# First self attention of a two-layer decoder: when pieces of the split weights are stored, where VectorE makes its low halves, and when experts' weights are copied

## The edit

SyncE issues the loads of x, Wo and its bias after the twelve stores and after the waits for their landing. VectorE moves a block out of PSUM first and then makes the low part of the block before it; the split of piece g + 4 follows in block g, from block 1 on. GpSimd copies five pairs of experts' weights in each batch, each when a given tile of scores has had its maximum taken (tiles 6, 11, 16, 21 and 26), and then writes a quarter of the zeros, ahead of that batch's reciprocal deviation; the semaphore of the zeros counts four DMAs.

```diff
@@ -152,6 +152,7 @@
     PARTS = 2 * KD
     PIECES, PIECE_SLOTS = 3 * KD, 5
     NEXT_X = TILES + 6
+    PACK_FROM, PACK_EVERY = 6, 5
     Q0, SC = NT, TILES + 2 * NT
     TA, TV, MM = TILES // 2, TILES // 2, 3 * KD + 2 * GROUPS + NT
     with ExitStack() as ctx:
@@ -224,9 +225,6 @@
             sp.dma_start(wk[:], chunked(Wk)).then_inc(w_k, 16)
             sp.dma_start(wv[:], chunked(Wv)).then_inc(w_v, 16)
             sp.dma_start(bv_row[:], bv.partition_broadcast(P)).then_inc(w_v, 16)
-            sp.dma_start(m.x_tok[:], x.rearrange("b (j p) d -> p (b j) d", p=P)).then_inc(x_tok_loaded, 16)
-            sp.dma_start(wo[:], chunked(Wo)).then_inc(w_out, 16)
-            sp.dma_start(bo_row[:], bo.partition_broadcast(P)).then_inc(w_out, 16)
             next_out = a["L1_attn_Wo"].rearrange("(g h p) n -> g p h n", h=2, p=P)
 
             def load_out(b):
@@ -268,6 +266,9 @@
                   .then_inc(s.piece_out[p % PIECE_SLOTS], 16)
             for i in range(PIECE_SLOTS):
                 sp.wait_ge(s.piece_out[i], held(i) * 16)
+            sp.dma_start(m.x_tok[:], x.rearrange("b (j p) d -> p (b j) d", p=P)).then_inc(x_tok_loaded, 16)
+            sp.dma_start(wo[:], chunked(Wo)).then_inc(w_out, 16)
+            sp.dma_start(bo_row[:], bo.partition_broadcast(P)).then_inc(w_out, 16)
             next_pieces(0)
             between(0)
             with sp.Fori(1, B - 1) as b:
@@ -465,15 +466,16 @@
                    .then_inc(s.piece_in[p % PIECE_SLOTS], 16)
 
             def batch(b, last_one, first_one=False):
+                def low_parts(g):
+                    dve.wait_ge(s.high_ready, b * PARTS + g + 1)
+                    for u in range(2):
+                        rows, head = slice(u * HD, (u + 1) * HD), 2 * (g % KD) + u
+                        to, part = (q_parts[HD:P, head, :], high[rows, g % 2, :]) if g < KD else (k_low[0:HD, head, :], k_high[rows, head, :])
+                        last = dve.tensor_tensor(to, whole[rows, g % 2, :], part.bitcast(F32), ALU.subtract)
+                    last.then_inc(s.low_done, 1)
+
                 for g in range(3 * KD):
                     c = g % KD
-                    if 1 <= g <= PARTS:
-                        dve.wait_ge(s.high_ready, b * PARTS + g)
-                        for u in range(2):
-                            rows, head = slice(u * HD, (u + 1) * HD), 2 * ((g - 1) % KD) + u
-                            to, part = (q_parts[HD:P, head, :], high[rows, (g - 1) % 2, :]) if g <= KD else (k_low[0:HD, head, :], k_high[rows, head, :])
-                            last = dve.tensor_tensor(to, whole[rows, (g - 1) % 2, :], part.bitcast(F32), ALU.subtract)
-                        last.then_inc(s.low_done, 1)
                     dve.drain()
                     if c == 0:
                         dve.wait_ge((w_q, w_k, w_v)[g // KD], 32)
@@ -489,8 +491,10 @@
                         dve.drain().then_inc(s.whole_ready, 1)
                     else:
                         dve.tensor_tensor(v_rows[:, c, :], mm[g % 2], bv_row[:], ALU.add).then_inc(s.mm.free, 1)
-                    if first_one and g + PIECE_SLOTS < PIECES:
-                        low_piece(g + PIECE_SLOTS)
+                    if 1 <= g <= PARTS:
+                        low_parts(g - 1)
+                    if first_one and 1 <= g <= PIECES - PIECE_SLOTS:
+                        low_piece(g + PIECE_SLOTS - 1)
                 for i in range(TILES + FEATS_LAG + 1):
                     if i == NEXT_X + NT - 1 and not last_one:
                         low_x(b + 1)
@@ -569,15 +573,20 @@
             pool.tensor_copy(wo_high[:], wo[:]).then_inc(s.wo_high_made, 1)
             pool.wait_ge(s.wo_high_made, 1)
             pool.tensor_tensor(wo_low[:], wo[:], wo_high[:].bitcast(F32), ALU.subtract).then_inc(s.wo_split, 1)
-            layernorm_rstd(pool, st, 0, m, s)
-            pack_experts(pool, packed, a)
             pool.memset(zeros[:], 0.0).then_inc(s.zeros_made, 1)
             pool.wait_ge(s.zeros_made, 1)
-            pool.dma_start(packed.sorted.rearrange("(p t) (u d) -> p (t u) d", p=P, u=2), zeros[:].unsqueeze(1).to_broadcast([P, 2 * packed.sorted_tiles, LATENT // 2])) \
-                .then_inc(packed.cleared, 16)
-            with pool.Fori(1, B) as b:
+            sorted_parts = packed.sorted.rearrange("(p t) (u d) -> p (t u) d", p=P, u=2)
+            part = 2 * packed.sorted_tiles // B
+            chosen = [(e, n) for e in range(EXPERTS) for n in range(PAIRS[e])]
+            each = len(chosen) // B
+            for b in range(B):
+                for i, (e, n) in enumerate(chosen[b * each:(b + 1) * each]):
+                    pool.wait_ge(s.max_ready, b * TILES + PACK_FROM + i * PACK_EVERY)
+                    pack_pair(pool, packed, a, e, n)
+                pool.dma_start(sorted_parts[:, b * part:(b + 1) * part], zeros[:].unsqueeze(1).to_broadcast([P, part, LATENT // 2])) \
+                    .then_inc(packed.cleared, 16)
                 layernorm_rstd(pool, st, b, m, s)
-            pool.wait_ge(packed.cleared, 16)
+            pool.wait_ge(packed.cleared, B * 16)
 
 
 def numbered(keys):
@@ -876,18 +885,16 @@
 ITEM_LOADS = 3 * sum(PAIRS) * 16
 
 
-def pack_experts(pool, packed, a):
-
-    for e in range(EXPERTS):
-        for n in range(PAIRS[e]):
-            to, at = packed.items[PAIR0[e] + n], slice(n * 2 * P, (n + 1) * 2 * P)
-            half = KL * LATENT
-            pool.dma_start(to[:, 0:half].rearrange("p (k n) -> p k n", k=KL), chunked(a[f"L0_ffn_e{e}_w1"][:, at])) \
-                .then_inc(packed.items_in, 16)
-            pool.dma_start(to[:, half:2 * half].rearrange("p (c n) -> p c n", c=2), chunked(a[f"L0_ffn_e{e}_w2"][at, :])) \
-                .then_inc(packed.items_in, 16)
-            pool.dma_start(to[:, 2 * half:PACKED], columns(a[f"L0_ffn_e{e}_b1"][at]), allow_slow_non_contiguous=True) \
-                .then_inc(packed.items_in, 16)
+def pack_pair(pool, packed, a, e, n):
+
+    to, at = packed.items[PAIR0[e] + n], slice(n * 2 * P, (n + 1) * 2 * P)
+    half = KL * LATENT
+    pool.dma_start(to[:, 0:half].rearrange("p (k n) -> p k n", k=KL), chunked(a[f"L0_ffn_e{e}_w1"][:, at])) \
+        .then_inc(packed.items_in, 16)
+    pool.dma_start(to[:, half:2 * half].rearrange("p (c n) -> p c n", c=2), chunked(a[f"L0_ffn_e{e}_w2"][at, :])) \
+        .then_inc(packed.items_in, 16)
+    pool.dma_start(to[:, 2 * half:PACKED], columns(a[f"L0_ffn_e{e}_b1"][at]), allow_slow_non_contiguous=True) \
+        .then_inc(packed.items_in, 16)
 
 
 def moe_weights(nc, ctx):
```

## What the kernel has to compute

```python
def _L0_attn_ref(x, Wq, bq, Wk, bk, Wv, bv, Wo, bo):
    # B, S, F = 4, 512, 512;  d = 8 heads of h = 64
    q, k, v = x @ Wq + bq, x @ Wk + bk, x @ Wv + bv
    q, k, v = (to_heads(q), to_heads(k), to_heads(v))
    scores = jnp.einsum('bdsh,bdth->bdst', q, k) / sqrt(8)
    weights = jax.nn.softmax(scores, axis=-1)
    feats = jnp.einsum('bdst,bdth->bdsh', weights, v)
    return feats.transpose(0, 2, 1, 3).reshape(B, S, F) @ Wo + bo

x = _layernorm(x + _L0_attn_ref(x, ...))
x = _layernorm(x + _L0_xattn_ref(x, ctx_1024, ...))
x = _layernorm(x + _L0_ffn_ref(x, ...))          # 8 experts, top 2
...
```

## Where the time went without the edit

| | |
|---|---|
| median of 3 runs | 2934.43 us (2927.72 to 2939.34) |
| profiled execution, its own time | 2915.34 us |
| its span in the profile | 2913.6 us |
| TensorE matmul busy | 2659.1 us (91%) |
| VectorE busy | 1802.9 us (62%) |
| ScalarE busy | 1419.1 us (49%) |
| GpSimd busy | 299.6 us (10%) |
| DMA queues | 25.2% (hardware), 7.1% (software) of 16 engines' span |

### Its profile

The page is one execution under the profiler, slowest core; times in us unless marked ns, Lnnn a source line. Parts: engine busy times, 40 slices in busy tenths (PEclk is TensorE's granted clock), DMA queues, the critical chain, the costliest instruction groups (busy, mean ns, idle before and its releaser), DMA issues. The chain is left out here.

```text
span 2913.6 us, 40788 instructions
## 1 busy us (share of the span) xinstructions
PE 2659.1 (91%) x12942; PEld 1728.9 (59%) x12942; DVE 1802.9 (62%) x3471; ACT 1419.1 (49%) x2974; POOL 299.6 (10%) x400
## 2 busy tenths in 40 slices
PE   5968999888999997799999999998899999997998
PEld 4655666434478884577677677776555555443444
DVE  3746666463644335565756756754677777875676
ACT  3524544332123332365355455554577676674665
POOL 0050000300441104000000000000210100100000
PEclk8989999999999999999999999998999999999999
DMA  5198621752478773413213223221000000001100
GB/s 224 65 158 134 227 80 40 234 198 69 152 226 246 242 232 108 181 52 137 96 53 144 88 91 120 80 87 55 5 9 2 9 2 6 2 2 51 44 23 29
DMA packets 121088, 291.54 MB, mean 100 GB/s; under 512 B 15232, under 2 KB 37776, under 8 KB 120112
## 3 DMA queue, kind: packets, MB, share of 16 engines
q1 hardware_dynamic: 104064, 236.33, 25.2%
q0 software_dynamic: 16816, 52.64, 7.1%
HBM read 227.85 MB, written 64.77 MB: 100 GB/s over the span
## 5 line engine op out<-in xcount | busy, mean ns | idle before, releaser
L2604 DVE TENSOR_REDUCE x_neg_max<-bank 128x1 f32<-128x512 f32 x512 | 327.4, 684 | 95.6 <-PE bank L2449 95.3
L2556 ACT ACTIVATE x_weights<-bank 128x512 f32<-128x512 f32 x512 | 279.1, 599 | 127.1 <-PE bank L2460 122.2
L1983 ACT ACTIVATE a_probs<-bank,a_neg_max 128x128 f32<-128x128 f32 (+3 forms) x256 | 136.2, 532 | 210.7 <-DVE a_neg_max L2077 206.5
L1883 PE MATMUL bank<-a_x_high,a_weights 128*128 128x512 f32 x640 | 221.1, 408 | 15.6 <-issue 6.0
L109 PEld LDWEIGHTS bank<-all_ident,a_probs 128*128 128x128 f32 x1200 | 151.4, 140 | 85.1 <-issue 46.3
L109 PE MATMUL bank<-all_ident,a_probs 128*128 128x128 f32 x1200 | 193.4, 273 | 3.1 <-ACT a_probs_t L1975 3.0
L1975 ACT COPY a_probs_t<-bank 128x128 f32<-128x128 f32 (+3 forms) x256 | 107.6, 420 | 143.0 <-PE bank L109 142.8
L1918 PE MATMUL bank<-a_k_cols,a_q_cols 128*128 128x128 f32 (+3 forms) x512 | 176.7, 434 | 0.5 <-DVE a_q_cols L2026 0.3
L1947 PE MATMUL bank<-a_wo,a_att_high 128*128 128x512 f32 x512 | 162.2, 398 | 3.9 <-DVE a_q_cols L2026 2.9
L1608 DVE TENSOR_TENSOR moe_acc<-bank,moe_acc 128x512 f32 x79 | 54.6, 692 | 170.4 <-PE bank L1274 170.2
L1263 PE MATMUL bank<-moe_gh_cols,moe_item 128*128 128x256 f32 x632 | 151.9, 383 | 2.9 <-DMA moe_item<-moe_items 2.4
(11 more groups left out here) (421 smaller groups left out, 5528.9 us busy)
## 6 DMA issues: line engine op xcount, KB each, us to landing
a_weights<-split_qkv SPq DMA_DIRECT2D x80, 512.0 KB, 3.7
moe_item<-moe_items SPq DMA_DIRECT2D x79, 257.0 KB, 3.8
moe_item<-moe_items SPq DMA_DIRECT2D x79, 256.0 KB, 3.6
a_pieces<-split_qkv SPq DMA_DIRECT2D x36, 512.0 KB, 7.5
a_wo<-split_out SPq DMA_DIRECT2D x8, 2048.0 KB, 7.8
a_wo<-split_out SPq DMA_DIRECT2D x16, 1024.0 KB, 10.0
split_qkv<-x_qkv_parts SPq DMA_DIRECT2D x12, 1024.0 KB, 5.1
moe_items<-in_L_ffn_e_w POOLq DMA_DIRECT2D x40, 256.0 KB, 45.5
```

Of the source, the lines that this page charges most:

```text
L1883: last = pe.matmul(mm[g % 2], weight[:, k, :], x[:, k, :], start=n == 0, stop=n == 3 * KD - 1)
L1983: act.activation(probs[:, n % SLOTS, 0:t], sc[n % 4][:, 0:t], ACT.Exp, bias=neg_max[:, n:n + 1], accum_out=row_sum[:, n:n + 1]).then_inc(s ...
L2556: act.activation(weights[:, chunk % 2, k, :], weight_banks[slot % 2], ACT.Exp).then_inc(s.weight.free, 1)
L2604: dve.tensor_reduce(neg_max[:, g % 2, j, h:h + 1], score_banks[slot % 3], AX.X, ALU.max, negate=True) \
```

## Forecast, written ahead of the run

The change was taken to act on the first 512 us, where TensorE does not always set the pace. Savings of 12, 13, 9 and 35 us, less 4 and 5 given back, sum to -60 us: 2874 us, range 2850 to 2900.

## On the chip

The edit saved 2.6% of the run time.

The changed kernel takes 2860.27 us, the median of 4 runs (2858.58 to 2863.69), where the kernel before took 2936.89 us in its 4 runs (2927.72 to 2944.54). The ratio of the runs is 0.9742, with a 95% interval of 0.9711 to 0.9772, so it is 2.6% faster. The profiled execution took 2858.58 us, with a span of 2856.8 us.

The account below looks back on a forecast made before the run.

Parts of the forecast that it names:

- The wait for a store that was issued behind x and Wo: First batch: ScalarE's 11.9 us wait to refill a slot, and the waits behind it, nearly all go with stores first, -12 us.
- VectorE's wait for ScalarE's split overlaps with other work: Later blocks of batch 0: ScalarE starts a block earlier, hiding most of VectorE's 2.6 us wait; seven blocks, -13 us.
- Burst of copies in batch 1: Batch 1, 144 us against 109 for batch 2: experts' copies spread over score phases let it run like batch 2, -35 us.
- VectorE's wait for ScalarE's high half in batches 1 to 3: Other batches: of this wait, 17.7 us on K blocks of all four batches, -9 us goes before TensorE limits.
- Given back, 9 us: Wo's later split on GpSimd may hold up batch 0's fourth head, +4 us; copies delay loads of next x, +5 us.
- The outcome feared most: Batches 1 to 3 each lose what batch 1 lost: 70 us on top, 34 won, about 2970 us; chance of slower 0.04.

## Afterwards

### Why the prediction was right on the main cause and low in its sum

The main cause of the result is that the copies of the experts' weights no longer run in one burst beside the loads that the projections of batch 1 wait for. That batch fell from 143.5 to 102.5 us. With the copies and zeros spread and nothing else changed it fell to 108.9, and the kernel took 0.9857 (0.9823 to 0.9891) of its time; with the whole change but all copies in one burst from 70 us on, batch 1 took 157.4 us and more than half of the gain was gone (ratio 0.9894 instead of 0.9742).

TensorE's waits in batch 1 of the kernel before show what the burst cost (from 150 to 300 us; waiter, releaser, us in total, times, longest us):

```profile
PE bank L312 <- DMA a_pieces<-split_qkv: 11.5, 3, 5.3
PE bank L310 <- DMA a_pieces<-split_qkv: 10.2, 1, 10.2
PE bank L109 <- DMA a_x_rows<-all_x_tok: 8.0, 1, 8.0
```

With the copies spread and nothing else changed all three are gone, and TensorE's busy time in the batch fell from 109.5 us, at a mean granted clock of 0.87, to 102.1 us at 0.98. So the burst cost both waits and clock.

How it works shows in the landing times: a 512 KB load of a piece took 26.5 us at the median between 154 and 290 us of the kernel before, beside the burst, and 3.7 us over the changed kernel, in its batch 1 alone too. These lines are from the DMA issues of that stretch before, and of the page after (KB each, median us to landing):

```profile
moe_items<-in_L_ffn_e_w POOLq DMA_DIRECT2D x40, 256.0 KB, 45.5
a_pieces<-split_qkv SPq DMA_DIRECT2D x12, 512.0 KB, 26.5
```

```profile
a_pieces<-split_qkv SPq DMA_DIRECT2D x36, 512.0 KB, 3.7
moe_items<-in_L_ffn_e_w POOLq DMA_DIRECT2D x40, 256.0 KB, 5.7
```

The loads are issued by SyncE and the copies by GpSimd, and the copies slow the loads down all the same. The Trainium skill, "DMA: Bandwidth & Descriptors", section "Issuing engines are not separate DMA queues", says that such DMAs run on the same 16 engines and interleave, whichever engine started them; the 26.5 us beside 3.7 us agree. Its section "Queues, rings and completion order" says that each of those engines takes turns between the queues packet by packet; by that a load shares with a deep queue of copies instead of waiting for its end, and the trace agrees, as loads issued from 154 us on landed after 26.5 us while GpSimd, behind the burst, could issue its next DMA only at 288 us. The runs show that the loads are slowed, not which shared part slows them.

Term by term, against the first self attention's own 81.3 us:

- *The wait for a store that was issued behind x and Wo, 12 us of batch 0.* Right: with the stores first and nothing else changed batch 0 was 13.5 us shorter, and the kernel's ratio 0.9962 (0.9941 to 0.9983).
- *In the blocks of batch 0 VectorE's wait for ScalarE's split overlaps with other work, seven blocks at 1.8 us, 13 us.* The mechanism was right and the size low. With VectorE's new order alone batch 0 was 17.0 us shorter. A Q block went from 5.63 to 3.17 us, as its loop lost nearly the whole wait of 2.6 us, and not 1.8 of it; a K block, where that wait was 3.3 us, went from 6.3 to between 3.2 and 3.6 us. Up to the last K block 20.7 us were won; the V blocks gave back 3.7.
- *Burst of copies in batch 1, 35 us.* Right: 34.6 us with the copies and zeros spread alone. The prediction put 23.6 us of TensorE's waits for loads of pieces into this batch; 21.7 lie there and 1.9 in batch 2. It left out the 8.0 us that TensorE waited there for the next x. Neither number entered its 35 us, which is the length of batch 1 less that of batch 2.
- *VectorE's wait for ScalarE's high half in batches 1 to 3, 9 us.* Mis-sized: with VectorE's new order and the stores first on top of spread copies the batches went from 108.9, 108.9 and 105.8 to 102.5, 102.6 and 101.2 us, which is 6.4, 6.3 and 4.6, 17 in all. I had counted only VectorE's waits on the K blocks. The time from one block to the next tells more: from 3.04 us (Q) and 3.66 us (K) to 2.75, and eight of them give 4 x 0.3 + 4 x 0.9 = 4.8 us a batch. The mean granted clock rose from 0.98 to 1.00 in batches 1 and 2, too, and TensorE's busy time there fell from 102.1 to 98.5 us.
- *Given back, 9 us: the split of Wo late, and copies in the way of the next x.* This step failed: none of it came. GpSimd had split Wo at 68 us, TensorE first used its low part at 110.7 us, and TensorE's waits of batch 0 hold none for it. One load of the next x, issued at 74 us beside the first copies, did land late, after 19.5 us instead of some 5.6, but TensorE waited for none of them, where it had waited 8.0 us for one under the burst.

So the sum was 60 us where 76.6 came at the medians and 81.3 in the stage. The time of 2860.27 us lies within the range of 2850 to 2900, 14 below the 2874 named. That is not luck of errors that cancel: every step that missed was counted too low, or was a loss that did not come.

In the profiles the parts also help one another, which the sum did not have. In the stage they give 11.8 us (stores), 16.1 (VectorE's order) and 34.1 (copies) alone, 62.0 in all, and 81.3 together: VectorE's new order won nothing in batches 1 and 2 as long as loads held them (148.4 and 111.2 us), and over 6 us in each once the copies were spread. The timed runs do not show this: the ratios of the three parts alone (0.9962, 0.9922, 0.9857) multiply to 0.9743, and the whole change has 0.9742. Each has an interval of 6 to 10 us to either side, which is too wide to settle 19 us, so the help rests on one profile of each kernel.

The outcome feared most, that a quarter of the copies and zeros does not drain within a score phase and slows the next batch as the burst slowed batch 1, did not happen when the copies were spread; with one early burst of all copies it did, for one batch.

### What to carry to other kernels

A background copy that nobody waits for still costs what the loads beside it lose, so issue it in small portions, tied to progress, in the phases that load little: the same copies cost 34.6 us in a burst at the start of a phase of loads (45.9 us with VectorE's new order in place, 148.4 us against 102.5), 55 us in a burst ahead of it, also with the new order, and nothing that could be seen when spread. Only one spacing of the copies was run. Look at the median time to landing of a critical load in each stretch, not over the whole program. In a loop across two engines, hand the finished block on first and do the work on the block before it afterwards. What that brings here is the time from block to block before, less the time of the next limit (3.66 us less TensorE's 2.75 for a K block), and it came only where no load held the loop.

### What the runs showed of the hardware that was not expected

- Once 40 copies of 256 KB and 20 of 1 KB were queued by GpSimd, a copy of the burst took 45.5 us to land (81.9 us for those issued last in the early burst), and the longest single wait of TensorE for a piece rose to 29.3 us. Why the early burst hurts one load that much more than the late one (10.2 us) was not tried.
- A stretch of the mixture of experts that the change does not touch took 161.6 us in one execution of the kernel before, and 182.3 us in another; the five profiles of the other kernels lie between 177 and 182. In the long ones VectorE stands still up to 16.4 us in front of its additions (13.6 in the changed kernel), which the short one does not show, and the profile does not resolve what released it (changed kernel, timeline of VectorE):

```profile
719.60 0.69 DVE L1422 TENSOR_TENSOR all_x_tok<-bank,all_x_tok 128x512 f32<-128x512 f32 x1 [13.64 <-remote]
```

In the two executions of the kernel before, TensorE's account makes up the difference: in the long one it waited 11.8 us for these additions, and it was busy for 150.8 us at a mean granted clock of 0.87 instead of 141.8 us at 0.92. Why VectorE stood still stays open. It is 20 us, as large as some parts of the change, so a difference between two profiles has to be read stage by stage.
